# Decoder layer on one core: six instead of four key tiles of a self-attention block summed on GpSimd

## The chip, the cores and the metric

The kernel runs on one core of a Trainium2 chip. The metric is the device time of one execution in microseconds (us), from the kernel's first to its last instruction and what lies around it; less is better. It is measured in several runs, of which the median counts, and one further view of the kernel is the trace of one profiled execution.

## The reference

One pre-norm decoder layer, float32, batch 4, 1024 tokens of width 512, 16 heads of width 32. The part that matters here is the first attention, which is causal:

```python
q, k, v = (proj(q_heads), proj(k_heads), proj(v_heads))
scores = jnp.einsum('bhqd,bhkd->bhqk', q, k) * scale
causal = jnp.triu(jnp.ones((S, S), bool), k=1)
scores = jnp.where(causal, -jnp.inf, scores)
attn = jax.nn.softmax(scores, axis=-1)
out = jnp.einsum('bhqk,bhkd->bhqd', attn, v)
...
x = x + _L0_attn_ref(_layernorm(x), ...)      # self attention, causal
x = x + _L0_xattn_ref(_layernorm(x), ctx_1024, ...)   # cross attention, 2048 keys
x = x + _L0_ffn_ref(_layernorm(x), ...)       # 4 experts, the best 2 of each token
```

## The kernel before

The layer is a row of phases: projections, self attention, output projection, projections, cross attention, output projection, routing, experts. Each phase writes its result to DRAM, and the next starts when it is over. Both attentions are built by one function, `attend` (L386); this case is about its causal use, named `self`.

**Tiling.** Four heads are worked on together. A *round* is one group of four heads of one batch entry; there are 16, four to a pass (`ROUNDS`, `PASSES`). A round has two blocks of 512 queries. The first sees 4 key tiles of 128 keys, the second 8, so that a round has 12 steps, numbered e = 0 to 11 here: e = 0 to 3 are tiles 0 to 3 of the first block, and e = 4 to 11 tiles 0 to 7 of the second. Tiles on the diagonal are cut (`first`, L437): tiles 0 to 3 of the second block are 512 queries wide, tiles 4 to 7 are 512, 384, 256 and 128 wide. The next round follows without a break, so its steps are e = 12, 13 and so on.

**A step.** For each of four heads TensorE multiplies keys by queries (L720), with a second matmul for the mask on the diagonal (L723), into one of three PSUM tiles `shifted`; ScalarE takes the exponential into `probs` (L832), which has four buffers of one step each (`PB` = 4). TensorE then multiplies values by `probs` into `out_ps` (L736, two steps at a time, in every even step), and it sums each query's probabilities into `sum_ps`, by matmuls with a matrix of ones (L747). Between these, TensorE computes the scores of a coming round (L708, L711), of which VectorE takes the negated row maxima (L881); these scores use a ring of three PSUM tiles. Maxima go to the query tiles by DRAM (L857, L862).

**Who sums.** Of the second block, `pool_tiles` names the tiles whose probabilities GpSimd adds up element by element into the tile `partial` instead (L663 for the first two, L665 for each further one, a tile for four heads each time). For those no L747 is issued; once all adds of the block are done, four matmuls turn `partial` into its share of `sum_ps` (L754, in `partial_sums`). The first block has no pooled tiles.

**Order.** It is fixed by loops over e. In every odd step TensorE issues, after the second head's matmul, `block_of_sums`: the L747 of steps e-3 and e-2 where these aren't pooled, and, if step e-2 ended a block with pooled tiles, `partial_sums`. So the sums of the second block lie at e = 9 (tiles 2 and 3) and at e = 13, in the next round (tiles 6 and 7, and then L754); tiles 0, 1, 4 and 5 are pooled. GpSimd's queue holds, in order of e, the adds and `scale` (L671, the product of a block's output with the inverse of its sums), the first block's at e = 9 ahead of that step's add, the second's at e = 17 ahead of the next round's first add. ScalarE takes the sums out of PSUM (L818) and VectorE inverts them in four pieces (L901). ScalarE may overwrite a buffer of `probs` when the values of four steps before, and their sum or add, are done (`probs_free`):

```python
if by_pool(old):
    act.wait_ge(pool_added.sem, pool_added.at(it, add_of(old) + 1 + back * NADD))
else:
    act.wait_ge(sum_done.sem, sum_done.at(it, summed.index(old) + 1 + back * NSUM))
```

TensorE waits ahead of L754 until all adds of the block are done:

```python
def partial_sums(it, q):
    pe.wait_ge(pool_added.sem, pool_added.at(it, adds_until(q)))
```

In the last pass the scores of a further pass are left out, so TensorE has less to do from the last third of its third round on.

Of the kernel before, what the change touches and what calls it, by code (L numbers as in the profile page):

```python
# [385 lines left out]
def attend(nc, name, q_parts, k_parts, v, out_t, keys, causal, ident, ident_b, mask, mask_t, ones):  # L386
# [40 lines left out]
    def sets_of(qb):  # L427
        return 4 * qb + 4 if causal else SETS
# [27 lines left out]

    def pool_tiles(qb):

        return {4: (), 8: (0, 1, 4, 5), 16: (0, 1, 2, 3, 4, 5, 8, 9, 10, 11, 12, 13)}[sets_of(qb)]

    def by_pool(e):

        return steps[e][2] in pool_tiles(steps[e][1])

    def starts_sum(e):

        _, qb, kt = steps[e]
        return kt == min(k for k in range(sets_of(qb)) if k not in pool_tiles(qb))
# [1323 lines left out]
```

## Time and profile before

| | |
|---|---|
| median of 3 runs | 4606.11 us (4603.25 to 4610.75) |
| the profiled execution | 4606.11 us |
| its span, first to last instruction | 4604.4 us |
| TensorE (PE), its matmuls | 4057.2 us busy, 88% of the span |
| VectorE (DVE) | 2742.5 us, 60% |
| GpSimd (POOL) | 2478.5 us, 54% |
| ScalarE (ACT) | 2095.8 us, 46% |
| mean granted TensorE clock | 0.926 of full |

Times in rows count from the start of the span. PE is TensorE's matmuls and PEld its weight loads; "idle before" in square brackets is how long the engine had nothing to do before an instruction, with what ended the wait. Rows that merge several instructions give the first start and the time until the last end. One matmul of float32 in L736, L747 and L754 leaves two records, so "x16" is 8 matmuls, or two tiles of four heads. The share of busy time over the whole span says little of one phase; self attention runs from about 380 to 1082 us.

### The profile page before, as it was taken

To read this page: it belongs to the slowest core of one execution; us is meant where nothing else is said; L and a number is where in the kernel's file an instruction comes from. 1 tells how busy PE (TensorE), PEld (TensorE's weight loads), DVE (VectorE), ACT (ScalarE), POOL (GpSimd) and SP (SyncE) were. 2 spreads that over 40 slices of the span, in tenths; PEclk is the share of its full clock that TensorE was granted. 3 is DMA by queue.
4 is the path that set the end of the run, shared out by engine and by line. 5 is a ranking of instruction groups with operands and counts; after the bars stand their busy time and mean duration, and the time that the engine had idled before them with its cause. 6 is when DMAs were issued, how large, how long until landed. Compare 5 with 4: busy or idle time off the path is not lost. (4 is left out here: it accounts for less than half of the span.)

```text
span 4604.4 us, 61752 instructions
## 1 busy us (share of the span) xinstructions
PE 4057.2 (88%) x21906; PEld 2506.8 (54%) x21906; DVE 2742.5 (60%) x4978; ACT 2095.8 (46%) x3869; POOL 2478.5 (54%) x927
## 2 busy tenths in 40 slices
PE   6998999997779998999999999999999653439997
PEld 5874555555568885444444444444444432328886
DVE  4436777772443336777777777777775332216665
ACT  2113555553121111666666666666666222216665
POOL 0001333331000002999999999999999224528887
PEclk9997999998889997999999999999999865569998
DMA  4546344314555555222222222222220465524444
GB/s 147 173 164 144 87 105 110 87 40 148 186 187 172 172 169 135 54 56 58 56 56 56 56 56 56 56 56 56 56 56 6 162 182 100 84 61 74 82 80 64
DMA packets 283654, 449.72 MB, mean 98 GB/s; under 512 B 31960, under 2 KB 132312, under 8 KB 277208
## 3 DMA queue, kind: packets, MB, share of 16 engines
q1 hardware_dynamic: 259640, 407.27, 33.9%
q0 software_dynamic: 19776, 36.85, 4.7%
q8 instruction: 158, 2.59, 0.2%
q10 hardware_dynamic: 3968, 2.10, 0.2%
q14 instruction: 112, 0.92, 0.1%
HBM read 267.22 MB, written 178.91 MB: 97 GB/s over the span
## 5 line engine op out<-in xcount | busy, mean ns | idle before, releaser
L665 POOL TENSOR_TENSOR cross_partial<-cross_partial,cross_probs 128x2048 f32<-128x2048 f32 x320 | 1465.7, 4580 | 66.5 <-ACT cross_probs L832 29.4
L881 DVE TENSOR_REDUCE cross_neg_max<-cross_scores 128x1 f32<-128x512 f32 x2048 | 1265.7, 677 | 395.2 <-PE cross_scores L708 395.1
L832 ACT ACTIVATE cross_probs<-cross_shifted 128x512 f32<-128x512 f32 x2048 | 1074.5, 606 | 743.3 <-PE cross_shifted L720 709.2
L708 PE MATMUL cross_scores<-cross_k_stack,cross_q_stack 96*128 96x512 f32 x2048 | 875.9, 437 | 39.4 <-DVE cross_neg_max L881 27.4
L720 PE MATMUL cross_shifted<-cross_q_stack,cross_k_stack 98*128 98x512 f32 x2048 | 850.6, 420 | 13.8 <-DMA cross_q_stack<-cross_neg_dram 5.8
L720 PEld LDWEIGHTS cross_shifted<-cross_q_stack,cross_k_stack 98*128 98x128 f32 x2048 | 387.2, 190 | 385.4 <-issue 236.4
L708 PEld LDWEIGHTS cross_scores<-cross_k_stack,cross_q_stack 96*128 96x128 f32 x2048 | 395.0, 193 | 287.2 <-DVE cross_neg_max L881 224.6
L832 ACT ACTIVATE self_probs<-self_shifted 128x512 f32<-128x512 f32 (+3 forms) x768 | 358.6, 492 | 367.1 <-PE self_shifted L723 286.2
L881 DVE TENSOR_REDUCE self_neg_max<-self_scores 128x1 f32<-128x512 f32 (+3 forms) x768 | 388.4, 548 | 208.1 <-PE self_scores L708 108.2
L736 PE MATMUL cross_out<-cross_probs,cross_v 128*32 128x512 f32 x4096 | 494.1, 600 | 0.0
L708 PE MATMUL self_scores<-self_k_stack,self_q_stack 96*128 96x512 f32 (+3 forms) x768 | 308.2, 422 | 23.6 <-DMA self_k_stack<-k_hi 10.0
L720 PE MATMUL self_shifted<-self_q_stack,self_k_stack 98*128 98x512 f32 (+3 forms) x768 | 298.4, 407 | 12.3 <-issue 11.6
L647 POOL MEMSET cross_neg_max<- 128x128 f32 x1 | 0.2, 210 | 441.2 <-POOLq L1719 441.2
L736 PEld LDWEIGHTS cross_out<-cross_probs,cross_v 128*32 128x32 f32 x4096 | 106.9, 109 | 231.1 <-issue 177.9
L720 PEld LDWEIGHTS self_shifted<-self_q_stack,self_k_stack 98*128 98x128 f32 x768 | 150.6, 197 | 110.7 <-issue 102.5
L663 POOL TENSOR_TENSOR cross_partial<-cross_probs 128x2048 f32<-128x2048 f32 x32 | 146.6, 4582 | 111.6 <-ACT cross_probs L832 111.5
L665 POOL TENSOR_TENSOR self_partial<-self_partial,self_probs 128x2048 f32<-128x2048 f32 (+1 forms) x32 | 128.4, 4014 | 123.1 <-ACT self_probs L832 123.1
L671 POOL TENSOR_TENSOR self_mixed<-self_out_sb,self_inv 128x512 f32<-128x512 f32 x32 | 40.8, 1274 | 281.3 <-issue 281.3
L708 PEld LDWEIGHTS self_scores<-self_k_stack,self_q_stack 96*128 96x128 f32 x768 | 159.4, 208 | 51.2 <-DVE self_neg_max L881 30.0
L1196 POOL DMA_INDIRECT lists<-route_pairs,route_place x128 | 137.5, 1074 | 87.5 <-DVE route_place L1327 45.0
L1395 PE MATMUL route_turned<-ident,route_x_n 128*128 128x128 f32 x128 | 26.8, 364 | 175.2 <-DVE route_xt_lo L1361 151.2
L901 DVE RECIPROCAL cross_inv<-cross_sum_sb 128x64 f32<-128x64 f32 x256 | 137.2, 540 | 67.5 <-ACT cross_sum_sb L818 67.5
(249 smaller groups left out, 6294.6 us busy)
## 6 DMA issues: line engine op xcount, KB each, us to landing
cross_k_stack<-k_hi SPq DMA_DIRECT2D x30, 1024.0 KB, 20.1
out_a_in<-attn SPq DMA_DIRECT2D x16, 1024.0 KB, 9.7
x<-out_y SPq DMA_DIRECT2D x16, 1024.0 KB, 5.3
kv_x_in<-in_ctx SPq DMA_DIRECT2D x16, 1024.0 KB, 5.4
k_hi<-kv_out_hi SPq DMA_DIRECT2D x64, 256.0 KB, 2.6
k_lo<-kv_out_lo SPq DMA_DIRECT2D x64, 256.0 KB, 3.2
v<-kv_out_n SPq DMA_DIRECT2D x64, 256.0 KB, 2.3
cross_v<-v SPq DMA_DIRECT2D x32, 512.0 KB, 25.1
```

The lines of the kernel that those rows point to most:

```text
L647: pool.memset(neg_max[:, :, :, :], 3.0e38).then_inc(filled.sem, 1)
L663: nc.gpsimd.tensor_tensor(total, probs[:, (e - 1) % PB, :, :], own, ALU.add).then_inc(pool_added.sem, 1)
L665: nc.gpsimd.tensor_tensor(total, total, own, ALU.add).then_inc(pool_added.sem, 1)
L671: nc.gpsimd.tensor_tensor(mixed[:, q % 2], out_sb[:, q % 2], inv[:, :], ALU.mult).then_inc(scaled.sem, 1)
L708: mm = nc.tensor.matmul(scores[at][:, 0:width], q_st[0:96, w, h, q0:q0 + P], k_st[0:96, w, h, half * WIDE:half * WIDE + width], start=True ...
L720: mm = nc.tensor.matmul(shifted[n % SHIFTED][:, f:], k_st[0:98, w, h, kt * P:(kt + 1) * P], q_st[0:98, w, h, qb * QB + f:(qb + 1) * QB], s ...
L736: mm = nc.tensor.matmul(out_ps[32 * h:32 * h + 32, f:], v_sb[:, w, kt, 32 * h:32 * h + 32], probs[:, e % NE % PB, h, f:], start=kt == 0, s ...
L832: nc.scalar.activation(probs[:, e % NE % PB, h, f:], shifted[n % SHIFTED][:, f:], ACT.Exp).then_inc(exped.sem, 1)
L881: nc.vector.tensor_reduce(neg_max[:, q % 2, column(a), half:half + 1], scores[n % (SLOTS * ROUNDS) % AHEAD][:, 0:width], AX.X, ALU.max, ne ...
L901: nc.vector.reciprocal(inv[:, cols], sum_sb[:, cols]).then_inc(inverted.sem, 1)
L1196: pool.indirect_dma_start(lists, bass.IndirectOffsetOnAxis(place[:, t, e:e + 1], 0), pairs[:, t, e, :], None).then_inc(listed, 16)
L1395: mm = nc.tensor.transpose(turned[t % 2][:, k, :], x_n[:, u, t, k * P:(k + 1) * P], ident[:, :])
```

## The change

One tuple in `pool_tiles`: for the block with 8 key tiles of self attention, tiles 2 and 6 are added by GpSimd too. Tiles 3 and 7 stay with TensorE. Cross attention (16 tiles) has the same list as before. The loops, buffers and waits are computed from this list.

```diff
     def pool_tiles(qb):
 
-        return {4: (), 8: (0, 1, 4, 5), 16: (0, 1, 2, 3, 4, 5, 8, 9, 10, 11, 12, 13)}[sets_of(qb)]
+        return {4: (), 8: (0, 1, 2, 4, 5, 6), 16: (0, 1, 2, 3, 4, 5, 8, 9, 10, 11, 12, 13)}[sets_of(qb)]
```

GpSimd's order, from the first add of a round to the `scale` of its second block. Before:

```order
L663 TENSOR_TENSOR self_partial<-self_probs 128x2048
L665 TENSOR_TENSOR self_partial<-self_partial,self_probs 128x2048
L671 TENSOR_TENSOR self_mixed<-self_out_sb,self_inv 128x512
L665 TENSOR_TENSOR self_partial<-self_partial,self_probs 128x4x384
L671 TENSOR_TENSOR self_mixed<-self_out_sb,self_inv 128x512
```

With the change, the same stretch:

```order
L663 TENSOR_TENSOR self_partial<-self_probs 128x2048
L665 TENSOR_TENSOR self_partial<-self_partial,self_probs 128x2048 x2
L671 TENSOR_TENSOR self_mixed<-self_out_sb,self_inv 128x512
L665 TENSOR_TENSOR self_partial<-self_partial,self_probs 128x4x384
L665 TENSOR_TENSOR self_partial<-self_partial,self_probs 128x4x256
L671 TENSOR_TENSOR self_mixed<-self_out_sb,self_inv 128x512
```

One add of full width (tile 2) stands ahead of tile 4's, and one of 256 columns for each of four heads (tile 6) behind tile 5's. Nothing else on GpSimd moves.

TensorE's order at e = 9, the difference (- before, + with the change):

```order
 L708 MATMUL self_scores<-self_k_stack,self_q_stack 128x384
 L711 MATMUL self_scores<-mask,ident_b 128x128
-L747 MATMUL self_sum<-self_probs,ones 32x512 x8
+L747 MATMUL self_sum<-self_probs,ones 32x512 x4
 L720 MATMUL self_shifted<-self_q_stack,self_k_stack 128x384
 L723 MATMUL self_shifted<-mask_t,ident_b 128x128
```

The four matmuls of tile 2 are gone. At e = 13, before:

```order
L711 MATMUL self_scores<-mask,ident_b 128x128
L747 MATMUL self_sum<-self_probs,ones 32x256 x4
L747 MATMUL self_sum<-self_probs,ones 32x128 x4
L754 MATMUL self_sum<-self_partial,ones 32x512 x4
L720 MATMUL self_shifted<-self_q_stack,self_k_stack 128x384
```

and with the change:

```order
L711 MATMUL self_scores<-mask,ident_b 128x128
L747 MATMUL self_sum<-self_probs,ones 32x128 x4
L754 MATMUL self_sum<-self_partial,ones 32x512 x4
L720 MATMUL self_shifted<-self_q_stack,self_k_stack 128x384
```

The four of tile 6 are gone, and L754 follows sooner. Of 9536 rows that such a listing has for TensorE, 16 go, one for each round; VectorE and ScalarE keep their instructions and their order.

## Rows read from the trace of the kernel before

**Rows 1.** Stretches: us, busy us (instructions) of engines, clock, DMA share, GB/s.

```profile
core 0: us, PE busy (x) PEld busy (x) DVE busy (x) ACT busy (x) POOL busy (x), PEclk, DMA share, GB/s
632.72:675.68 42.96, 42.41 (x337) 23.14 (x333) 31.19 (x61) 24.33 (x52) 15.09 (x5) 1.00 0.46 100
```

**Rows 2.** Timeline of GpSimd, one round and the next one's start.

```profile
632.72 1.28 POOL L671 TENSOR_TENSOR self_mixed<-self_out_sb,self_inv 128x512 f32<-128x512 f32 x1 [19.11 <-issue]
634.83 4.58 POOL L663 TENSOR_TENSOR self_partial<-self_probs 128x2048 f32<-128x2048 f32 x1 [0.83 <-ACT self_probs L832]
647.35 4.57 POOL L665 TENSOR_TENSOR self_partial<-self_partial,self_probs 128x2048 f32<-128x2048 f32 x1 [7.94 <-ACT self_probs L832]
651.88 1.27 POOL L671 TENSOR_TENSOR self_mixed<-self_out_sb,self_inv 128x512 f32<-128x512 f32 x1
653.12 3.46 POOL L665 TENSOR_TENSOR self_partial<-self_partial,self_probs 128x1536 f32<-128x1536 f32 x1
675.68 1.28 POOL L671 TENSOR_TENSOR self_mixed<-self_out_sb,self_inv 128x512 f32<-128x512 f32 x1 [19.11 <-issue]
```

**Rows 3.** Timeline of TensorE at the sums of this round, e = 9 and e = 13.

```profile
647.94 1.92 PE L747 MATMUL self_sum<-self_probs,ones 128*32 128x512 f32 x16
649.79 0.44 PE L720 MATMUL self_shifted<-self_q_stack,self_k_stack 98*128 98x384 f32 x1
...
660.76 0.86 PE L747 MATMUL self_sum<-self_probs,ones 128*32 128x256 f32 x16
661.33 0.24 PEld L754 LDWEIGHTS self_sum<-self_partial,ones 128*32 128x32 f32 x8
661.44 1.04 PE L754 MATMUL self_sum<-self_partial,ones 128*32 128x512 f32 x8
662.41 0.44 PE L720 MATMUL self_shifted<-self_q_stack,self_k_stack 98*128 98x384 f32 x1
```

**Rows 4.** Timeline of ScalarE around both places.

```profile
647.22 0.78 ACTq L857 DMA_DIRECT2D self_neg_dram<-self_neg_rows  x2
650.35 1.52 ACT L832 ACTIVATE self_probs<-self_shifted 128x384 f32<-128x384 f32 x3 [1.81 <-PE self_shifted L723]
651.49 0.24 ACTq L862 DMA_DIRECT2D self_q_stack<-self_neg_dram  x1
...
662.96 1.36 ACT L832 ACTIVATE self_probs<-self_shifted 128x384 f32<-128x384 f32 x3 [1.73 <-PE self_shifted L723]
664.49 0.38 ACT L832 ACTIVATE self_probs<-self_shifted 128x256 f32<-128x256 f32 x1 [0.16 <-PE self_shifted L723]
```

**Rows 5.** Timeline of VectorE, the same places.

```profile
643.13 0.94 DVE L901 RECIPROCAL self_inv<-self_sum_sb 128x128 f32<-128x128 f32 x1
647.30 0.94 DVE L901 RECIPROCAL self_inv<-self_sum_sb 128x128 f32<-128x128 f32 x1
650.63 1.96 DVE L881 TENSOR_REDUCE self_neg_max<-self_scores 128x1 f32<-128x512 f32 x4 [1.39 <-PE self_scores L708]
...
663.15 0.29 DVE L881 TENSOR_REDUCE self_neg_max<-self_scores 128x1 f32<-128x128 f32 x1 [1.59 <-PE self_scores L711]
```

**Rows 6.** Timeline of GpSimd in cross attention, adds that wait for one another.

```profile
1822.40 4.58 POOL L663 TENSOR_TENSOR cross_partial<-cross_probs 128x2048 f32<-128x2048 f32 x1 [50.28 <-ACT cross_probs L832]
1827.13 47.16 POOL L665 TENSOR_TENSOR cross_partial<-cross_partial,cross_probs 128x2048 f32<-128x2048 f32 x10
```

**Rows 7.** Timeline, the block of the last round but one.

```profile
1038.99 3.47 POOL L665 TENSOR_TENSOR self_partial<-self_partial,self_probs 128x1536 f32<-128x1536 f32 x1
...
1043.95 1.04 PE L754 MATMUL self_sum<-self_partial,ones 128*32 128x512 f32 x8
```

**Rows 8.** Timeline, the last round: GpSimd, and TensorE's last sums.

```profile
1057.07 4.57 POOL L663 TENSOR_TENSOR self_partial<-self_probs 128x2048 f32<-128x2048 f32 x1 [4.86 <-ACT self_probs L832]
1066.12 4.56 POOL L665 TENSOR_TENSOR self_partial<-self_partial,self_probs 128x2048 f32<-128x2048 f32 x1 [4.48 <-ACT self_probs L832]
...
1071.86 3.45 POOL L665 TENSOR_TENSOR self_partial<-self_partial,self_probs 128x1536 f32<-128x1536 f32 x1
...
1075.37 1.07 PE L754 MATMUL self_sum<-self_partial,ones 128*32 128x512 f32 x8 [1.10 <-POOL self_partial L665]
```

**Rows 9.** Stretches of the last rounds and after them, columns as in Rows 1.

```profile
1041.00:1047.00 6.00, 5.94 (x64) 3.15 (x60) 0.00 (x0) 4.48 (x12) 1.46 (x1) 1.00 0.00 0
1072.00:1082.00 10.00, 3.33 (x46) 1.62 (x46) 3.39 (x4) 2.29 (x7) 4.58 (x2) 0.90 0.07 26
1082.00:1092.00 10.00, 1.64 (x8) 1.64 (x9) 0.00 (x0) 0.00 (x0) 0.00 (x0) 0.50 0.65 230
```

## The prediction

> **What bounds the kernel now.** I read the busy time by stretches first, then the timelines of the four engines over one round, then the end of the phase. In one round of self attention TensorE's matmuls are busy 42.41 of 42.96 us at the full clock, VectorE 31.19, ScalarE 24.33, GpSimd 15.09 [rows 1]. The round repeats exactly: GpSimd's `scale` starts at 632.72 and again at 675.68 [rows 2]. So TensorE sets the pace and GpSimd has 28 us free in a round, in pieces: 19.1 us before `scale`, 7.94 us before tile 4's add [rows 2]. What TensorE no longer does shortens the phase, provided that nothing else comes last at the places that follow, and that GpSimd's longer chain still ends before TensorE asks for it at L754.
>
> **What goes from TensorE.** At e = 9 the sums of tiles 2 and 3 take from 647.94 to 649.79, 1.85 us; a lone tile of that width, at L754, takes from 661.44 to 662.41, 0.97 us [rows 3]. Leaving tile 2 out saves the difference, 0.88 us. At e = 13 tile 6 (256 columns) and tile 7 (128) take together from 660.76 to 661.44, 0.68 us [rows 3]. Half of the 0.88 us, by columns, is 0.44; two thirds of 0.68 is 0.45; from this pair, in which work follows without a break, I take 0.43. **The sum is 1.31 us a round.** Bounds: half of the pair, 0.92, with 0.45, is 1.37; and 0.85 with 0.40 is 1.25, if the pair has some fixed time that stays. The two places are on the path: TensorE issues in order, and the matmuls of the next head stand behind.
>
> **Does the gain survive there?** After the sums at e = 9 ScalarE had been idle for 1.81 us and VectorE for 1.39; after those at e = 13, 1.73 and 1.59 [rows 4, 5]. All exceed what is taken (0.88 and 0.43). Both engines had caught up and were waiting for TensorE, and still will, for less long. The row maxima's way through DRAM keeps its distance: the load is issued at 651.49 [rows 4], behind the removed work, and its reader comes later. Only from the two writes (issued from 647.22, until 648.00) to this load does the distance fall, from 3.5 to 2.6 us; I cost it at nothing, and if the writes were late, ScalarE would wait there by that much.
>
> **What is added to GpSimd.** Tile 2: one add of full width, 4.57 us [rows 2], and since it waits for the add before it, 0.14 us of hand-over (4.58 us long at 1822.40, next start 1827.13 [rows 6]: 0.15; ten take 47.16, so 4.72 each). Tile 6: 1024 elements for each partition. Widths of 512, 1536 and 2048 took 1.28, 3.46 and 4.57 us [rows 2]. The slope from 1536 to 2048, 2.17 ns an element, gives 2.35 for 1024; from 512 to 1536, the middle is 2.37. The tile-5 form is four pieces of 384, so I take 2.41 us, and 2.55 with the hand-over. Both together are 7.3 us a round on GpSimd, against the 28 us free.
>
> **Where they lie.** Tile 2's add follows tile 1's, which ends at 634.83 + 4.58 = 639.41, and ends at 644.1; tile 4's starts at 647.35 by ScalarE's exponential [rows 2], so nothing moves. Tile 2's buffer is wanted again at e = 10, some 651 [rows 4]. Behind tile 4's add come `scale` and tile 5's, whose end is 653.12 + 3.46 = 656.58 [rows 2]; tile 6's then ends at 659.13. That buffer is wanted at 664.49 - 1.31 = 663.2 [rows 4]. And L754: its weight load starts at 661.33 [rows 3], which by the 1.31 us saved since tile 4's add becomes 660.02. **The slack is 0.9 us**; before it was 4.75. This holds in 14 rounds: 14 x 1.31 = 18.3 us saved.
>
> **The last two rounds are different**, since TensorE runs ahead without the further scores. In the last but one, tile 5's add ends at 1038.99 + 3.47 = 1042.46 and L754 starts at 1043.95 [rows 7]. Now tile 6's ends at 1042.46 + 2.55 = 1045.01, and L754 starts at 1045.07 (0.06 us from the add's end to the matmul, as between 1071.86 + 3.45 and 1075.37 [rows 8]). The clock of this reading is tile 4's add, ahead of both removals, so the round gains nothing and pays 1.12 us. In the last round tile 1's add ends at 1061.64 and tile 2's at 1066.35; with 0.14 of hand-over tile 4's starts at 1066.49 instead of 1066.12 [rows 8], 0.37 late. L754 waited for GpSimd already, 1.10 us [rows 8], so tile 6's 2.55 us is added whole. Together 2.92 us. All behind it (sums taken out, inverted, scaled, stored) moves along and ends the phase.
>
> **The sum: -18.3 + 1.1 + 2.9 = -14.3 us.** The profiled execution took 4606.11 us (span 4604.4), which is also the median, so 4591.8 us, 0.3% less. The three runs lie within 7.5 us, so about 0.2%, 9.2 us, is what can be told from no change.
>
> A rule speaks against the direction of the change. GpSimd spends 4.57 us on what costs TensorE 0.88. The Trainium skill ("GPSIMD Engine Reference", section 4.1, engine selection) advises against GpSimd for elementwise work with two inputs, as VectorE is about twice as fast. Were the adds on the path, the 7.3 us for 1.3 would cost some 6 us in each of 16 rounds, near 4700 us; the idle time in the rows decides for the other sum, except at the end, where it is the add's price that is paid.
>
> **The rivals.**
>
> *A narrower slack.* If tile 6's add costs as much as the 384-wide one, 3.46 us, GpSimd ends 1.05 us later: 0.15 us of wait in 14 rounds, 2.1, and 1.05 twice at the end, 2.1: 4596.0. For it: strided pieces may cost more than their columns. Against: 3.46 for 1536 columns is near to the line through the others.
>
> *GpSimd becomes the bound, slower.* If the add costs by instruction and not by column, 4.57 us, it ends 2.16 us later than I say: TensorE waits 1.26 us at L754 in 14 rounds, 17.6, and 4.3 more at the end: 4613.7 us. It decides from 3.3 us on, where waits begin, and from 4.1 us the whole change gains nothing. Against it: the three widths.
>
> *VectorE and GpSimd hinder each other, slower.* Tile 2's add lies, from 639.5 to 644.1, in a stretch where VectorE works nearly without a break. If VectorE had to wait for it, 4.6 us in each of 16 rounds would be lost: 4591.8 + 73 = 4665. Against it: an inversion during tile 4's add (647.30) took 0.94 us, as one with GpSimd idle (643.13) [rows 5]. The Trainium skill ("Advanced Engine Details and Errata", VectorE Performance Modes, mode summary) says that VectorE's second port is shared with GpSimd, so that instructions of either block each other where VectorE runs in a two-port mode. By that rule the rival would be true only for such instructions, and these rows show none.
>
> *The time is not TensorE's.* The sums may hide work of the others that then comes last; then nothing is gained and only the end is paid: 4606.1 + 4.0 = 4610. Against it: the idle times of ScalarE and VectorE.
>
> *The clock.* In the last but one round TensorE waits about 2.5 us (from 1042.6) in a stretch at full clock [rows 9]; after its last work at 1076.4 the clock stayed full for some us and was at 0.50, the 1.2 GHz level, from 1082 [rows 9]. Should the clock fall in the wait, the 5.94 us of work in such a stretch would take up to twice as long: some 4 us, so 4596.
>
> **How the numbers follow.** Forecast 70%, at 4591.8; its own range 4587 to 4597 (the bounds of the saving, 14 x 0.06 = 0.8 each way, and the spread of runs, -3 and +4.6). Narrower slack 8% (4596), clock 7% (4596), time not TensorE's 6% (4610), GpSimd the bound 5% (4614), hindering 2% (4665); 2% for what I don't see. The range from 4586 to 4602 leaves out the last four. Faster by over 0.2% (under 4596.9): nearly all of the forecast, and a little over half of the two at 4596, 74%. Slower by over 0.2% (over 4615.3): 2% hindering, and half of the GpSimd case and of the unseen, 5%. Within: 21%.
>
> **What would show it.** Right: rounds of 41.65 us; L747 at e = 9 of x8 and 0.97 to 1.0 us to the next start; a 256-wide add of 2.4 us that ends about 0.9 us before the weight load of L754; 7.3 us more of GpSimd a round, 116 in all; L754's waits only in the last two rounds, 2.5 and about 3.6 us. Wrong: L754 waiting for `self_partial` in each round, longer reductions or inversions on VectorE at 640 to 644, adds that take longer than 4.58 us, or ScalarE waiting for GpSimd at a buffer of `probs`.

## The result, and the profile after

The changed kernel takes 4595.93 us in the median of 11 runs (4587.02 to 4599.57), the kernel before, in 11 runs beside them, 4606.01 (4602.05 to 4614.44). The ratio is 0.9973, with a 95% interval from 0.9963 to 0.9982, that is 8 to 17 us less. The forecast was 14.3 us less, 4591.8, and a range from 4586 to 4602. The profiled execution took 4593.63 us, with a span of 4591.9 against 4604.4.

One round of self attention, by stretches (us, busy us and instructions of PE, PEld, DVE, ACT, POOL, the clock, DMA share, GB/s), answering to [rows 1]:

```profile
627.16:668.81 41.65, 41.11 (x321) 22.62 (x317) 31.18 (x61) 24.32 (x52) 22.03 (x8) 1.00 0.47 103
```

It takes 41.65 us in place of 42.96. GpSimd works 6.94 us more, VectorE and ScalarE work as long as they did. GpSimd's timeline of this round, answering to [rows 2], where a merged row gives the first start and the time until the last end:

```profile
627.16 1.28 POOL L671 TENSOR_TENSOR self_mixed<-self_out_sb,self_inv 128x512 f32<-128x512 f32 x1 [15.29 <-issue]
629.25 4.58 POOL L663 TENSOR_TENSOR self_partial<-self_probs 128x2048 f32<-128x2048 f32 x1 [0.81 <-ACT self_probs L832]
633.97 4.56 POOL L665 TENSOR_TENSOR self_partial<-self_partial,self_probs 128x2048 f32<-128x2048 f32 x1
641.77 4.56 POOL L665 TENSOR_TENSOR self_partial<-self_partial,self_probs 128x2048 f32<-128x2048 f32 x1 [3.23 <-ACT self_probs L832]
646.29 1.28 POOL L671 TENSOR_TENSOR self_mixed<-self_out_sb,self_inv 128x512 f32<-128x512 f32 x1
647.52 6.00 POOL L665 TENSOR_TENSOR self_partial<-self_partial,self_probs 128x1536 f32<-128x1536 f32 x2
```

Tile 2's add (633.97) starts 0.14 us after tile 1's ends and is over 3.2 us before tile 4's exponentials are. The last row is tile 5's and tile 6's adds; the group of tile 6's, by shape, over 460 to 1035 us:

```profile
L665 POOL TENSOR_TENSOR self_partial<-self_partial,self_probs 128x1024 f32<-128x1024 f32 x14 | 33.3, 2379 | 2.0
```

It takes 2.38 us. I call *chain* what GpSimd does from tile 4's add on, ahead of TensorE's L754: that add, `scale`, and the adds of tiles 5 and 6. Its *slack* is the time from its end to L754's weight load. The chain ends at 647.52 + 6.00 = 653.52. TensorE at the two places, answering to [rows 3]:

```profile
642.36 1.07 PE L747 MATMUL self_sum<-self_probs,ones 128*32 128x512 f32 x8
643.36 0.44 PE L720 MATMUL self_shifted<-self_q_stack,self_k_stack 98*128 98x384 f32 x1
...
654.32 0.43 PE L747 MATMUL self_sum<-self_probs,ones 128*32 128x128 f32 x8
654.46 0.24 PEld L754 LDWEIGHTS self_sum<-self_partial,ones 128*32 128x32 f32 x8
654.57 1.04 PE L754 MATMUL self_sum<-self_partial,ones 128*32 128x512 f32 x8
655.54 0.44 PE L720 MATMUL self_shifted<-self_q_stack,self_k_stack 98*128 98x384 f32 x1
```

At e = 9 the sum takes 1.00 us to the next start (1.85 before), at e = 13 0.25 us to L754 (0.68). L754's weight load (654.46) comes 0.94 us after the chain's end, with no wait. ScalarE and VectorE after both places, answering to [rows 4, 5]:

```profile
643.91 1.52 ACT L832 ACTIVATE self_probs<-self_shifted 128x384 f32<-128x384 f32 x3 [0.95 <-PE self_shifted L723]
656.09 1.36 ACT L832 ACTIVATE self_probs<-self_shifted 128x384 f32<-128x384 f32 x3 [1.30 <-PE self_shifted L723]
...
644.19 1.96 DVE L881 TENSOR_REDUCE self_neg_max<-self_scores 128x1 f32<-128x512 f32 x4 [0.53 <-PE self_scores L708]
656.28 0.29 DVE L881 TENSOR_REDUCE self_neg_max<-self_scores 128x1 f32<-128x128 f32 x1 [1.16 <-PE self_scores L711]
```

They still wait for TensorE, by what was taken from it less. The end of the phase is another picture. TensorE's and GpSimd's timeline over the last two rounds, and two stretches, answering to [rows 7 to 9]:

```profile
1021.52 5.95 POOL L665 TENSOR_TENSOR self_partial<-self_partial,self_probs 128x1536 f32<-128x1536 f32 x2
1027.52 1.93 PE L754 MATMUL self_sum<-self_partial,ones 128*32 128x512 f32 x8 [1.87 <-POOL self_partial L665]
1031.61 2.92 PE L736 MATMUL self_out<-self_probs,self_v 128*32 128x512 f32 x16
...
1058.65 5.92 POOL L665 TENSOR_TENSOR self_partial<-self_partial,self_probs 128x1536 f32<-128x1536 f32 x2
1064.62 1.93 PE L754 MATMUL self_sum<-self_partial,ones 128*32 128x512 f32 x8 [5.23 <-POOL self_partial L665]
```

```profile
1025.00:1030.00 5.00, 3.13 (x21) 0.87 (x20) 0.00 (x0) 1.47 (x4) 2.34 (x1) 0.73 0.00 0
1060.00:1066.00 6.00, 1.38 (x8) 0.20 (x8) 0.00 (x0) 0.00 (x0) 4.43 (x2) 0.62 0.04 16
```

L754 waits for GpSimd in both rounds and takes 1.93 us where it took 1.04 and 1.07. The granted clock is 0.73 and 0.62 in the two stretches: it has fallen to its 1.2 GHz level (half of full) for part of each.

**Where the time went.** I measure the phase from the start of the first round's first add to the start of the last `scale`, and a round from one tile-1 add to the next. Before, from 419.74 to 1080.65, 660.91 us; after, from 420.73 to 1070.78, 650.05. Rounds 0 to 13 gained 18.47 us together, the last but one (38.85 us in place of 34.95) lost 3.90, the last (27.29 in place of 23.58) lost 3.71: 10.86 less. The phase began 0.99 us later, and what follows it was 2.63 us shorter; the change edits nothing there, and two traces of the changed kernel on one chip (e9, e11) differ by 6.1 us in what follows the phase. Together these are the 12.5 us between the spans.

### The profile page after: what moved, and what is told of

It is laid out like the page before. It is cut to its first block and busy times, and to the rows that moved or that the text cites. A ratio compares the mean times of both kernels' runs of the same rounds, so it can differ in the third digit from the quotient of the medians.

```text
span 4591.9 us, 61304 instructions
## 1 busy us (share of the span) xinstructions
PE 4037.6 (88%) x21650; PEld 2496.3 (54%) x21650; DVE 2741.6 (60%) x4978; ACT 2095.8 (46%) x3869; POOL 2588.9 (56%) x959
## 5 line engine op out<-in xcount | busy, mean ns | idle before, releaser
L665 POOL TENSOR_TENSOR self_partial<-self_partial,self_probs 128x2048 f32<-128x2048 f32 (+1 forms) x64 | 239.5, 3742 | 52.7 <-ACT self_probs L832 48.0
```

The costliest lines, as they stand in the source:

```text
L665: nc.gpsimd.tensor_tensor(total, total, own, ALU.add).then_inc(pool_added.sem, 1)
```

## The experiments

The open question was the last two rounds: they were forecast to pay 4.0 us and paid 7.6. The rivals were the lengthened chain, the clock, and chance. All experiments ran on another chip or at another time than the result, beside runs of the kernel before (4593 to 4595 us there), so totals are compared by their ratio to it, with a 95% interval in brackets, and traces by the rounds of the phase. The kernel before was profiled only beside the result. That its rounds can be set beside those of the experiments is borne out by the changed kernel, whose rounds 0 to 13 took 583.91 us there and 584.06 and 584.25 in e9 and e11. Diffs are against the changed kernel, cut to what matters, unless said otherwise, and where a kernel has more lines, its line numbers are higher.

| kernel | first add to last scale | rounds 0 to 13 | last but one | last | ratio to before |
|---|---|---|---|---|---|
| before | 660.91 | 602.38 | 34.95 | 23.58 | 1 |
| the forecast | 646.6 | 584.1 | 36.07 | 26.50 | 0.9969 |
| the change | 650.05 | 583.91 | 38.85 | 27.29 | 0.9973 (0.9963 to 0.9982) |
| e1 old list in the last two rounds | 642.68 | 584.15 | 34.94 | 23.59 | 0.9958 (0.9944 to 0.9971) |
| e2 tile 2 alone | 648.20 | 590.19 | 34.08 | 23.93 | 0.9965 (0.9952 to 0.9979) |
| e3 tile 6 alone | 659.24 | 596.29 | 36.03 | 26.92 | 1.0000 (0.9991 to 1.0009) |
| e4 seven tiles | 659.03 | 590.40 | 39.96 | 28.67 | 0.9997 (0.9988 to 1.0006) |
| e5 waits filled | 647.51 | 584.12 | 36.05 | 27.34 | 0.9956 (0.9942 to 0.9969) |
| e6 fewer tiles at the end | 642.19 | 584.24 | 34.09 | 23.86 | 0.9950 (0.9936 to 0.9964) |
| e7 scale behind the adds | 646.82 | 585.81 | 35.00 | 26.01 | 0.9959 (0.9945 to 0.9973) |
| e8 seven tiles, scale behind, few at the end | 637.40 | 581.07 | 34.08 | 22.25 | 0.9939 (0.9926 to 0.9953) |
| e9 the change again | 647.37 | 584.06 | 36.03 | 27.28 | 0.9966 (0.9952 to 0.9979) |
| e10 waits filled again | 647.58 | 584.18 | 36.07 | 27.33 | 0.9964 (0.9950 to 0.9977) |
| e11 the change, third look | 647.56 | 584.25 | 36.04 | 27.27 | (one run) |

### e1: the last two rounds as before

The lists are asked for by pass and round. The counts of the semaphores follow, in lines that are not shown.

```diff
+    def tail(it, e):
+        return causal and it == PASSES - 1 and e >= 0 and steps[e][0] >= ROUNDS - 2
+
+    def tiles_at(it, e):
+        return (0, 1, 4, 5) if tail(it, e) and steps[e][1] == 1 else pool_tiles(steps[e][1])
```

> Six tiles by GpSimd in rounds 0 to 13, four in the last two rounds. Theory (the last two rounds give back what they pay in waits for GpSimd and in a lowered clock): the 14 rounds keep 41.65 us each, the last two are as before, 34.9 and 23.6 us, no L754 waits in the last but one and about 1.1 us in the last, the clock stays full until after the last sums. From the first add to the last scale 642.5 us (before 660.9, with the change 650.1); median 18.4 us under before, 4587.6. Rival (the missing microseconds were lost outside self attention, by chance): the phase is shorter, but the total stays near 4596.

Measured: the two rounds take 34.94 and 23.59 us, the phase 642.68, and the total is 0.42% less, 19 us. The price sits in these two rounds. The rounds show it (642.68 us for the phase against 647.37 in e9); the ratios, 0.9958 and 0.9966, can't tell the two kernels apart. Its last L754 is that of [rows 8], at the full clock:

```profile
1056.77 1.06 PE L767 MATMUL self_sum<-self_partial,ones 128*32 128x512 f32 x8 [1.10 <-POOL self_partial L678]
```

### e2 and e3: tile 2 alone, tile 6 alone

```diff
-        return {4: (), 8: (0, 1, 2, 4, 5, 6), ...
+        return {4: (), 8: (0, 1, 2, 4, 5), ...
```

> Tile 2 alone moved to GpSimd, tile 6 back on TensorE. Theory: each round 0.86 to 0.88 us under before, 42.15 us; GpSimd's chain from tile 4's add to L754 is as short as before, so the last but one round gains 0.9 too, the clock stays full, and the last pays 0.4. From the first add to the last scale 648 us, total 12.8 us under before, 4593, that is at least as good as the whole change. Rival (cost of VectorE or TensorE beside the full-width add at 639 to 644): rounds of over 42.3 us.

```diff
-        return {4: (), 8: (0, 1, 2, 4, 5, 6), ...
+        return {4: (), 8: (0, 1, 4, 5, 6), ...
```

> Tile 6 alone moved to GpSimd, tile 2 back on TensorE. Theory: each round 0.43 us under before, 42.6 us, 6.1 in 14; the last but one round pays 1.1 us of wait, the last 2.5 us; if the clock falls in the wait (some 1.5 us here) up to 3.5 us more. From the first add to the last scale 658.5 to 662 us, total within 3 us of before, 4603 to 4608: tile 6 is worth nothing. Rival (L754's wait is not what the last rounds pay): 4600.

Measured for tile 2 alone: (602.38 - 590.19) / 14 = 0.87 us a round, the last but one gains 0.87 too, the last loses 0.35; the total is 0.35% less, which can't be told from the whole change (0.34% in e9). For tile 6 alone: 0.435 us a round, 6.1 in 14, of which the last two rounds take back 1.08 and 3.34 (in the last, L754 took 1.94 us, at the low clock, where it takes 1.07): the phase gains 1.7 us and the total nothing that can be told. The two savings add up to 1.31.

### e4: seven tiles

```diff
-        return {4: (), 8: (0, 1, 2, 4, 5, 6), ...
+        return {4: (), 8: (0, 1, 2, 4, 5, 6, 7), ...
```

> Tile 7 added by GpSimd too (seven of eight; tile 3 stays on TensorE). Theory (slack of 0.94 us ahead of L754): GpSimd's chain grows by about 1.4 us, TensorE saves 0.25, so L754 waits about 0.75 us in every round and rounds take 42.15 us, 0.5 more than with six; the last two rounds pay 1.4 us more each. From the first add to the last scale 660 us, total about 4606, the whole gain gone. Rival (the slack is larger than read): rounds of 41.4 us and a total under 4596.

Measured: L754 waits in all 16 rounds, in a full one thus:

```profile
658.91 1.07 PE L754 MATMUL self_sum<-self_partial,ones 128*32 128x512 f32 x8 [0.59 <-POOL self_partial L665]
```

and rounds take 42.11 us, 0.46 more than with six. The adds of tiles 5 to 7 take 7.41 us where those of 5 and 6 took 6.00. So the slack was what it was read as: the chain grows by 1.41 us, TensorE arrives 0.25 us sooner, and 0.94 us of slack leave a wait of 0.72 (the row shows 0.59 of it as idle). Of this TensorE has the 0.25 back, so 0.47 a round. One tile further, the gain of the total is gone (0.9997); the phase keeps 1.9 us. Its last two rounds take 3.9 and 1.4 us more than in e9, and in the last but one the clock fell.

### e5: the waits filled, and e9 to e11: is it the clock?

Seven and ten matmuls whose results nobody reads go ahead of L754 in the last two rounds.

```diff
+    FILL = (7, 10)
...
+            def fill(it, q):
+                if not causal or it != PASSES - 1 or q < NQ - 3:
+                    return
+                pe.wait_ge(maxed.sem, maxed.at(it, SLOTS * ROUNDS))
+                for n in range(FILL[q == NQ - 1]):
+                    nc.tensor.matmul(scores[n % 2][:, :], k_st[0:96, 3, 0, 0:P], q_st[0:96, 3, 0, 0:WIDE], start=True, stop=True)
+
             def partial_sums(it, q):
+                fill(it, q)
```

> The change as it is, with 7 and 10 matmuls of no use put ahead of L754 in the last two rounds, where TensorE would idle. Theory (of what the last but one round loses, 1.1 us is GpSimd's chain and 2.8 us the lowered clock): with TensorE at work the clock stays full, the last but one round takes 36.1 us (38.85 with the change, 34.95 before), the last 26.5 (27.3), L754 takes 1.05 us in both; first add to last scale 646.5 us; total 14.3 us under before. Rival (the clock isn't what costs): the last but one round stays at 38.8 us or grows.

Measured: the last but one round takes 36.05 us, as expected, but the last 27.34, not 26.5:

```profile
1022.70 1.88 PE L757 MATMUL self_scores<-self_q_stack,self_k_stack 96*128 96x512 f32 x7
1024.96 1.07 PE L763 MATMUL self_sum<-self_partial,ones 128*32 128x512 f32 x8 [0.39 <-POOL self_partial L666]
...
1053.95 2.60 PE L757 MATMUL self_scores<-self_q_stack,self_k_stack 96*128 96x512 f32 x10
1059.30 1.94 PE L763 MATMUL self_sum<-self_partial,ones 128*32 128x512 f32 x8 [2.75 <-POOL self_partial L666]
```

Ten matmuls filled only 2.6 us of the last wait, 2.75 us stayed, and L754 again took 1.94. That the last but one round kept its clock needs a control, which the kernel of the change itself gives:

> The change itself once more, beside e10 on the same chip. If TensorE's wait in the last but one round is what lowers its clock, this profile again shows L754 at about 1.9 us there and a round of 38 to 39 us. If the fall was chance, the round takes 36.0 us and L754 1.05 us. Total 10 to 14 us under before.

> The change with matmuls of no use in the waits, again. By the clock theory the last but one round takes 36.05 us again and the total is 2 to 4 us under e9; by chance alone there is no steady difference.

> A third look at the change. Clock theory: last but one round 38 to 39 us, L754 there at 1.9 us. Chance: 36.0 and 1.05.

Measured, the two L754 of e9:

```profile
1025.94 1.06 PE L754 MATMUL self_sum<-self_partial,ones 128*32 128x512 f32 x8 [2.18 <-POOL self_partial L665]
1060.23 1.94 PE L754 MATMUL self_sum<-self_partial,ones 128*32 128x512 f32 x8 [5.23 <-POOL self_partial L665]
```

and e11 has the same (1.06 and 1.93). So in two of three profiles of the change the clock did not fall in the last but one round, although TensorE waited as long (2.18 and 2.17 us, 1.87 where it fell). My clock theory was half right. In the last round, with a wait of 5.2 us, L754 ran at the low clock in all three, which is 0.87 us (1.94 less 1.07). In the last but one the fall is not steady; when it came, it cost 38.85 - 36.03 = 2.8 us. The filling gained nothing in the phase (647.51 and 647.58 against 647.37 and 647.56). In the total e10 lies 3.0 us under e9, as the clock theory had it, but their runs overlap (4575.59 to 4580.21 and 4574.92 to 4582.88), and e11 with no filling took 4576.28.

All the kernels together say more of the wait. Over the last two rounds of all thirteen traces, L754 ran at the low clock, for most of its time at least, each of the nine times that it had waited for 2.75 us or more, once in the four times with 1.87 to 2.31 us, and never in the six with 0.39 to 1.30 us or the seven with no wait. Three of them:

```profile
1061.73 1.07 PE L754 MATMUL self_sum<-self_partial,ones 128*32 128x512 f32 x8 [2.31 <-POOL self_partial L665]
1073.47 1.94 PE L754 MATMUL self_sum<-self_partial,ones 128*32 128x512 f32 x8 [4.01 <-POOL self_partial L665]
1037.08 1.93 PE L754 MATMUL self_sum<-self_partial,ones 128*32 128x512 f32 x8 [3.93 <-POOL self_partial L665]
```

They are the last L754 of e2 and of e3, and that of the last but one round of e4. So the fall goes with the long wait of the last round: it was there in each kernel that waited so long, and gone where a shorter list took the wait away (e1, e2, e6 and e8). Whether a wait of some 2 us makes one likelier is open.

### e6: fewer tiles at the end

The diff is against e1.

```diff
-        return (0, 1, 4, 5) if tail(it, e) and steps[e][1] == 1 else pool_tiles(steps[e][1])
+        if tail(it, e) and steps[e][1] == 1:
+            return (0, 1, 2, 4, 5) if steps[e][0] == ROUNDS - 2 else (0, 1, 2, 4)
+        return pool_tiles(steps[e][1])
```

> Six tiles in rounds 0 to 13, tiles 0, 1, 2, 4, 5 in the last but one and 0, 1, 2, 4 in the last. Theory: 14 rounds of 41.65 us, the last but one 34.1 as with tile 2 alone, and in the last L754 no longer waits for GpSimd: 22.3 us (23.6 before); first add to last scale 640.5 us (642.7 with the old list there), total 20.4 us under before. Rival (TensorE's extra sum of tile 5 eats what the wait gave): the last round stays at 23.6.

Measured: 34.09 us in the last but one round, 23.86 in the last, where 22.3 was expected. L754 no longer waits, yet a pair of value products in that round took 3.31 us, where the same pair took 1.92 in e8: the low clock (0.86 as the mean of 1038 to 1050 us), this time with no wait of TensorE's over 0.23 us ahead of it.

```profile
1041.90 1.97 PE L735 MATMUL self_shifted<-self_q_stack,self_k_stack 98*128 98x512 f32 x4 [0.23 <-ACT self_probs L847]
...
1044.58 3.31 PE L751 MATMUL self_out<-self_probs,self_v 128*32 128x512 f32 x16
```

In e8:

```profile
1041.71 1.92 PE L754 MATMUL self_out<-self_probs,self_v 128*32 128x512 f32 x16
```

The last round of e8, with the same lists, takes 22.25 us: the expectation holds where the clock does. The total is 0.50% less.

### e7: the first block's scale behind the adds

```diff
-                    if (e >= SCALE_LAG or not begins) and ends_block(e - SCALE_LAG):
-                        scale(it, qindex(e - SCALE_LAG))
+                    for lag in ((SCALE_LAG, SCALE_LAG + 3) if causal else (SCALE_LAG,)):
+                        if (e >= lag or not begins) and ends_block(e - lag) and (not causal or (steps[e - lag][1] == 0) == (lag > SCALE_LAG)):
+                            scale(it, qindex(e - lag))
...
                 if not more:
+                    if causal:
+                        scale(it, NQ - 2)
                     scale(it, NQ - 1)
```

> The change as it is, with GpSimd's scale of the first block moved from between the adds of tiles 4 and 5 to behind tile 6's add. Theory (the chain of adds and scale ahead of L754 sets the loss at the end): the chain ends 1.1 us sooner, slack 2.1 us; full rounds stay at 41.65; the last but one takes 35.0 us (38.85) with a wait of 1.2 us and the full clock, the last 26.2; first add to last scale 645 us, total 16 us under before. Rival (VectorE or ScalarE wait for the later scale): rounds over 41.7.

Measured: 35.00 and 26.01 us in the last two rounds, 1.03 and 1.27 us less than in e9, for a chain that is shorter by a `scale` of 1.28: the chain's length is what they pay. Full rounds stay at 41.67 us, but for one, of 43.62 in place of 41.99, whose stretches show the clock and no wait for GpSimd:

```profile
510.00:513.00 3.00, 2.87 (x17) 1.63 (x20) 2.97 (x7) 1.84 (x4) 2.45 (x1) 0.75 0.00 0
513.00:516.00 3.00, 3.00 (x17) 0.68 (x17) 1.87 (x4) 0.26 (x1) 0.00 (x0) 0.68 0.00 0
```

### e8: seven tiles with the chain shortened

The edits of e7 and e6, and the list of e4 for all other rounds.

> Seven tiles in rounds 0 to 13, scale of the first block behind the adds, and in the last two rounds the lists of e6. Theory: moving scale gives 1.1 us of slack, the seventh add takes 1.4, so L754 has about 0.4 us to spare and its wait is gone; rounds take 41.4 us, 0.25 less than with six; first add to last scale 637 us, total 24 us under before. Rival (slack misread): L754 waits in every round and rounds take 41.7 or more.

Measured: no wait for `self_partial` anywhere, rounds of 41.43 us, the phase 637.40 us, and 0.61% less than before in total, 28 us, of which the phase shows 23.5. A full round, its chain from tile 4's add to tile 7's, and L754 (here L772) behind it:

```profile
626.51:667.94 41.43, 40.88 (x313) 22.45 (x309) 31.18 (x61) 24.30 (x52) 23.33 (x9) 1.00 0.52 106
641.12 12.10 POOL L680 TENSOR_TENSOR self_partial<-self_partial,self_probs 128x2048 f32<-128x2048 f32 x4 [3.23 <-ACT self_probs L850]
653.68 1.07 PE L772 MATMUL self_sum<-self_partial,ones 128*32 128x512 f32 x8
```

The chain ends at 653.22, 0.46 us before L754. The seventh tile, which in e4 cost 0.46 us a round, gains 0.24 once `scale` stands behind the adds (41.43 us against 41.67 in e7). That is 3.4 us in 14 rounds, too little to be told in the totals: of the 10 us that this phase is shorter than the change's, the greater part comes from the last two rounds (56.33 us against 63.31 in e9).

## Why the prediction was right, and where it was off

**TensorE sets the pace and loses 1.31 us a round:** 42.96 - 41.65 = 1.31; the two terms, 0.88 and 0.43, came out as 0.87 and 0.435 (e2, e3). Fourteen rounds: 18.47 us, 18.3 forecast. So the rival in which the time is not TensorE's is refuted, and so is the sum in which GpSimd's 7 us are paid in each round: they lie in its idle time.

**ScalarE and VectorE stay hidden:** their idle times fell to 0.95 and 0.53 us, 1.30 and 1.16, by what was taken. The shorter way of the row maxima through DRAM cost nothing that shows, and ScalarE waits for GpSimd at no buffer of `probs`.

**GpSimd's chain fits:** tile 6's add took 2.38 us (2.41 taken), the slack is 0.94 us (0.9). e4 shows that it is real, e7 what stands in the chain. That adds cost by column refutes the two rivals in which they don't. GpSimd's busy time grew by 6.94 us a round; the 7.3 of the forecast count the hand-overs between adds too.

**VectorE beside the added work:** inversions during tile 2's add take 0.94 us, what they took, and the whole of VectorE's work in a round is 31.18 us (31.19). The Trainium skill ("Advanced Engine Details and Errata", VectorE Performance Modes) says that instructions of GpSimd and those of VectorE in a two-port mode block each other; no such blocking shows in these instructions:

```profile
635.36 0.94 DVE L901 RECIPROCAL self_inv<-self_sum_sb 128x128 f32<-128x128 f32 x1
637.55 0.94 DVE L901 RECIPROCAL self_inv<-self_sum_sb 128x128 f32<-128x128 f32 x1
```

**The last two rounds** were the mis-sized term: 4.0 us forecast, 4.8 in e9 and e11, 7.6 in the profiled execution beside the result. The chain's part was right: 36.03 us for the last but one in e9 (36.07 forecast), with a wait of 2.18 (2.5), and in the last, L754 starts 21.13 us after tile 1's add where it was 18.30, 2.83 us later for 2.92 forecast. But the last round paid 3.70: what I left out is that L754 itself, after the long wait, runs at 1.2 GHz, 0.87 us more. Also, among the signs to look for, I put this wait at 3.6 us, and it is 5.23: my own terms give 1.10 + 0.37 + 2.55 + 1.31 = 5.33, as TensorE also arrives 1.31 us sooner; the slip doesn't touch the sum.

In the profiled execution the clock also fell in the last but one round, 2.8 us. I had this as a rival at 7% and about 4 us, and took the wait for its cause, which e9 and e11 don't bear out as a rule. How many of the other ten runs of the result had this fall is not known, as only one was profiled. The phase thus gained 13.4 us in two traces (e9, e11) and 10.9 in that one, where 14.3 was forecast. The measured 8 to 17 us hold all three, and can't tell them apart.

## What to carry to other kernels

Work moved off the bounding engine gains its full price only as long as the helper's chain, counted from the last common event to the consumer, ends first: write down that slack before adding one more piece, since the next one (here 1.4 us against 0.94) turns the gain into a wait in every round. Look at the last rounds of a phase separately: the bounding engine runs ahead there, and a longer helper chain is paid whole; a smaller share for the helper in the last rounds, unrelated work moved behind the chain, and the seventh tile that this makes room for, brought the phase from 647.4 us (e9) to 637.4 (e8), and the ratio from 0.9966 to 0.9939. One profile is too little to give a fall of the clock its cause: take the same kernel's a second and a third time.

## What the hardware did that I had not expected

TensorE's clock fell to its 1.2 GHz level for a few microseconds in the middle of busy stretches: one full round of e7 (1.6 us longer) and the last of e6 (1.6 us longer than in e8), with no wait of TensorE's over 0.8 us near. It is rare: of the 182 full rounds in the thirteen traces, only that one of e7 shows it. And after waits of like length the clock fell once and stayed twice, in one kernel: 1.93 us for the same four matmuls in one profile of the change, 1.06 in two. The Trainium skill ("TensorE: Matmul & The Clock Gate", Part 1, The HAM clock gate) says of the clock's rise at a kernel's start that it comes after a differing number of matmuls from run to run, since the monitor's window runs freely. Here it is the fall that differs between profiles of one kernel.

Most of what sets runs of one kernel apart, up to 12 us, seems to lie outside this phase. In e9, e10 and e11, one chip and kernels that differ by the filling alone, the phase took 647.37, 647.58 and 647.56 us, and what follows it, with the same code, 3514.0, 3504.4 and 3507.9. Why is not known.

The waits ahead of the last L754 and its time, over the kernels: 1.10 us and 1.06 (e1), 2.31 and 1.07 (e2), 2.75 and 1.94 (e5), 4.01 and 1.94 (e3), 4.18 and 1.74 (e7, whose clock fell just after L754's start, at 1061.0), 5.23 and 1.94 (e9), 6.83 and 1.94 (e4).
